# Scores in fp32, both parts of the rows in one product, the first query chunk by part, and the scales split elsewhere

### What does this kernel compute?

```python
x = x + matmul(fake_quant(layernorm(x)), fake_quant(ctx))      # 8 bits, K = 2048
h = layernorm(x)
q = (h @ Wq).reshape(b, s, 32, 64)                             # Wq 2048 x 2048
k, v = h @ Wkv                                                 # Wkv 2048 x 128: one head of keys and values
scores = einsum('bqhd,bkd->bhqk', q, k) / 8 + alibi, causal
x = x + einsum('bhqk,bkd->bqhd', softmax(scores), v).reshape(b, s, 2048) @ Wo
W = scales[g] * (nibble(qweight) - (nibble(qzeros)[g] + 1))    # 4-bit weights, groups of 128 rows
x = x + layernorm(x) @ W + bias
```

### Which lines change?

- The scores are one fp32 product of the query rows and of `k_pair`, in place of three fp32r products of split operands; neither is split any more.
- `xt` and `hd` hold their two parts side by side, so that the key/value product and the row sums multiply the upper weight by both parts in one product of 512 columns; VectorE adds the two halves. In the row sums' stage, TensorE's wait is split in two.
- The first chunk of the query product goes by part: the products by the weights' upper parts need no lower part and stand first. VectorE's lower part of granule 0 comes after the normalisation.
- The scales' upper part is written by ScalarE in the attention loop, their lower part by VectorE at its end; before, VectorE did both in the output product.
- ScalarE's queue loads the four quantisation parameters, in place of SyncE's.

```diff
 
         @block.sync
         def _(sp):
-            for i, p in enumerate((s1, z1, s2, z2)):
-                sp.dma_start(prm_row[0:1, i:i + 1], p.unsqueeze(0)).then_inc(prm_loaded, 16)
-
             sp.dma_start(resid[:, 0, :], x[0]).then_inc(x_loaded[0], 16)
...
-            def q_t_hi(u):
+            def q_t_out(u):
...
-                nc.scalar.activation(qt_hi[:, u % B], bank[:, QT_BANK, :].rearrange("p (t m) -> p t m", t=4),
-                                     ACT.Copy).then_inc(qt_hi_out, 1)
+                nc.scalar.activation(qt[:, u % B], bank[:, QT_BANK, :].rearrange("p (t m) -> p t m", t=4),
+                                     ACT.Copy).then_inc(qt_out, 1)
+
+            def upper_scales(h):
+                act.wait_ge(scales_loaded[h], 16 * (GROUPS // HALVES))
+                nc.scalar.activation(scale_hi[:, h], scale[:, h], ACT.Copy).then_inc(scale_hi_set, 1)
...
+            for i, p in enumerate((s1, z1, s2, z2)):
+                act.dma_start(prm_row[0:1, i:i + 1], p.unsqueeze(0)).then_inc(prm_loaded, 16)
...
                 upper_w(w)
             sqrt_of(3)
+            for g in range(4):
+                upper(1, g)
             act.wait_ge(wkv_loaded, 16)
             act.wait_ge(at_done, B)
             nc.scalar.activation(kv_hi_t, kv_raw[:], ACT.Copy).then_inc(kv_hi_set, 1)
-            for g in range(4):
-                upper(1, g)
...
+                if n in (2, 3):
+                    upper_scales(n - 2)
...
-            act.wait_ge(rs_done, 1)
-            nc.scalar.activation(rsum_t.bitcast(F32R), bank[:, 7, 0:B * P], ACT.Identity,
-                                 bias=one_row[:]).then_inc(rs_set, 1)
+            act.wait_ge(rs_sum, 1)
+            nc.scalar.activation(rsum_t.bitcast(F32R), rtmp, ACT.Copy).then_inc(rs_set, 1)
...
             colsums(1)
-            remainder_w(0)
             for n in range(NCH):
                 ins = first_residual(1, n)
             moments(1, ins)
             reciprocal_sd(3)
             normalise(1).then_inc(norm_set, 1)
-            remainder_w(1)
+            remainder_w(0)
             for g in range(4):
                 remainder(1, g)
-            remainder_w(2)
-            remainder_w(3)
+            for w in range(1, 4):
+                remainder_w(w)
             dve.wait_ge(kv_hi_set, 1)
...
-            nc.vector.tensor_copy(kv_t[:], bank[:, HEADS_BANK, 0:B * P]).then_inc(kv_out, 1)
+
+            link(nc.vector.tensor_copy(kv_t[:], bank[:, HEADS_BANK, 0:B * P]))
+            nc.vector.tensor_tensor(kv_t[:], bank[:, HEADS_BANK, B * P:2 * B * P], kv_t[:], ALU.add).then_inc(kv_out, 1)
             dve.wait_ge(vt_done, 1)
             nc.vector.tensor_copy(v_rows[:], bank[:, HEADS_BANK, B * P:B * P + B * DH].rearrange("p (b d) -> p b d", b=B)
                                   ).then_inc(v_out, 1)
-            dve.wait_ge(k_hi_set, 2)
-            for a in range(2):
-                half = slice(a * DH, (a + 1) * DH)
-                nc.vector.tensor_tensor(k_split[half, 1, :, a, :],
-                                        k_t[half, :].rearrange("p (b k) -> p b k", b=B),
-                                        k_split[half, 0, :, a, :].bitcast(F32),
-                                        ALU.subtract).then_inc(k_lo_set, 1)
-
-            def q_t_lo(u):
-                dve.wait_ge(qt_hi_out, u + 1)
-                nc.vector.tensor_tensor(qt_lo[:, u % B], bank[:, QT_BANK, :].rearrange("p (t m) -> p t m", t=4),
-                                        qt_hi[:, u % B].bitcast(F32), ALU.subtract).then_inc(qt_lo_out, 1)
+
+            def lower_scales(h):
+                dve.wait_ge(scale_hi_set, h + 1)
+                nc.vector.tensor_tensor(scale[:, h], scale[:, h], scale_hi[:, h], ALU.subtract).then_inc(scale_set, 1)
...
-                q_t_lo(ua)
                 remainder_w(4 * n + 2)
-                q_t_lo(ub)
...
                 probs_t_out(ub)
+                if n == 3:
+                    lower_scales(0)
+            lower_scales(1)
             heads_lo(UNITS - 1)
...
-            for h in range(HALVES):
-                remainder_w(W_O + 11 + h)
-                dve.wait_ge(scales_loaded[h], 16 * (GROUPS // HALVES))
-                link(nc.vector.tensor_copy(scale_hi[:, h], scale[:, h]))
-                nc.vector.tensor_tensor(scale[:, h], scale[:, h], scale_hi[:, h], ALU.subtract).then_inc(scale_set, 1)
-            remainder_w(W_O + 13)
+            for i in range(11, 15):
+                remainder_w(W_O + i)
             nibbles(0)
             second_residual(2, 0)
             second_residual(2, 1)
-            remainder_w(W_O + 14)
+            remainder_w(W_O + 15)
             dve.wait_ge(corr_hi, 1)
             nc.vector.scalar_tensor_tensor(out=corr_r[:], in0=corr_r[:].bitcast(F32), scalar=part_lo[:, 0:1],
                                            in1=corr, op0=ALU.mult, op1=ALU.add).then_inc(corr_split, 1)
-            remainder_w(W_O + 15)
             dve.wait_ge(scale_set, HALVES)
             ffn_upper(0)
...
 
+            dve.wait_ge(rs_done, 1)
+            link(nc.vector.tensor_scalar(rtmp, bank[:, 7, 0:B * P], one_row[:], None, ALU.add))
+            nc.vector.tensor_tensor(rtmp, bank[:, 7, B * P:2 * B * P], rtmp, ALU.add).then_inc(rs_sum, 1)
             dve.wait_ge(rs_set, 1)
-            link(nc.vector.tensor_scalar(rtmp, bank[:, 7, 0:B * P], one_row[:], None, ALU.add))
             nc.vector.scalar_tensor_tensor(out=rsum[:], in0=rsum_t, scalar=part_lo[:, 1:2], in1=rtmp,
                                            op0=ALU.mult, op1=ALU.add).then_inc(rs_out, 1)
...
 
+            def q_by_upper(w, b):
+
+                pe.wait_ge(w_hi_set, w + 1)
+                pe.wait_ge(lo_out, 4 * (b + 1))
+                if b == 1:
+                    pe.wait_ge(resid1, B * NCH)
+                for x_part in (xt_hi, xt_lo):
+                    for t in range(4):
+                        k = 4 * (w - W_Q) + t
+                        mm(bank[:, Q_BANK[b], :], x_part[:, k, b * P:(b + 1) * P],
+                           hi_slots[slot_of(w)][:, t * CH:(t + 1) * CH], start=k == 0 and x_part is xt_hi, stop=False)
+
+            def q_by_lower(w, b):
+                pe.wait_ge(w_lo_set, w + 1)
+                for t in range(4):
+                    k = 4 * (w - W_Q) + t
+                    ins = mm(bank[:, Q_BANK[b], :], xt_hi[:, k, b * P:(b + 1) * P],
+                             lo_slots[slot_of(w)][:, t * CH:(t + 1) * CH], start=False, stop=k == KT - 1)
+                if b == B - 1:
+                    ins.then_inc(w_used, 1)
+                elif k == KT - 1:
+                    ins.then_inc(q_done, 1)
+
             def q_granule(w, b):
                 n, kq = divmod(w - W_Q, 4)
                 pe.wait_ge(w_lo_set, w + 1)
-                if n == 0:
-                    pe.wait_ge(lo_out, 4 * (b + 1))
-                    if b == 1:
-                        pe.wait_ge(resid1, B * NCH)
-                elif kq == 0:
+                if kq == 0:
...
 
             def keys_values():
+
                 pe.wait_ge(kv_lo_set, 1)
                 pe.wait_ge(lo_out, 8)
                 pe.wait_ge(resid1, B * NCH)
                 for k in range(KT):
                     c = slice(k * P, (k + 1) * P)
-                    for left, right, first, last in ((kv_hi_t, xt_hi, True, False), (kv_hi_t, xt_lo, False, False),
-                                                     (kv_lo_t, xt_hi, False, True)):
-                        ins = mm(bank[:, HEADS_BANK, 0:B * P], left[:, c], right[:, k, :],
-                                 start=first and k == 0, stop=last and k == KT - 1)
+                    if k > 0:
+                        mm(bank[:, HEADS_BANK, 0:B * P], kv_lo_t[:, c], xt_hi[:, k, :], start=False, stop=False)
+                    ins = mm(bank[:, HEADS_BANK, :], kv_hi_t[:, c], xt[:, :, k, :], start=k == 0, stop=k == KT - 1)
+                    if k == 0:
+                        mm(bank[:, HEADS_BANK, 0:B * P], kv_lo_t[:, c], xt_hi[:, k, :], start=False, stop=False)
                 ins.then_inc(kv_done, 1)
 
...
+                    pe.wait_ge(k_set, 2)
                 else:
                     pe.wait_ge(score_out, u)
                 for t in range(PAIRS):
-                    for q_part, part, first, last in ((qt_hi, 0, True, False), (qt_hi, 1, False, False),
-                                                      (qt_lo, 0, False, True)):
-                        ins = mm(bank[:, SCORE_BANK + t // 2, (t % 2) * 2 * P:(t % 2 + 1) * 2 * P],
-                                 q_part[:, b, t, :], k_split[:, part, b].rearrange("p a k -> p (a k)"),
-                                 start=first, stop=last)
+                    ins = mm(bank[:, SCORE_BANK + t // 2, (t % 2) * 2 * P:(t % 2 + 1) * 2 * P],
+                             qt[:, b, t, :], k_pair[:, b].rearrange("p a k -> p (a k)"), start=True, stop=True)
                 ins.then_inc(score_done, 1)
 
...
```

(90 more changed lines are left out.)

### What did one profiled run look like?

One profiled execution on the slowest core, in us unless ns is written; L12 is line 12 of the kernel. 1 busy time (PEld: TensorE's weight loads), 2 busy tenths in 40 slices (PEclk: granted clock), 3 DMA queues, 4 the chain that ended last, 5 costly groups with the idle time before them and its releaser, 6 DMA issues.

```text
span 430.2 us, 4695 instructions
## 1 busy us (share of the span) xinstructions
PE 376.7 (88%) x1830; PEld 279.9 (65%) x1836; DVE 326.4 (76%) x364; ACT 220.5 (51%) x266; POOL 9.6 (2%) x43
## 2 busy tenths in 40 slices
PE   0285577866999999999999989999799999999996
PEld 0121232323888887877877867888578878888884
DVE  4699788769941594794784965599999899999922
ACT  2967988896243395386474645535505233444000
POOL 6000000000000000000000001000000000000000
PEclk9999898999799999999999999999989999999999
DMA  7999999994072394393537321997100000000022
GB/s 278 425 421 421 419 424 422 417 393 187 2 270 94 136 233 159 131 246 117 192 99 277 114 98 34 312 314 292 69 2 1 2 0 0 2 0 2 0 98 98
DMA packets 24273, 77.43 MB, mean 180 GB/s; under 512 B 1626, under 2 KB 1802, under 8 KB 19210
## 3 DMA queue, kind: packets, MB, share of 16 engines
q1 hardware_dynamic: 24092, 77.01, 49.4%
q10 hardware_dynamic: 160, 0.13, 0.1%
HBM read 74.91 MB, written 2.10 MB: 179 GB/s over the span
## 4 chain that ended last, share of the span: by engine, by line
PE 65%; DVE 16%; DMA 8%; ACT 7%; issue 3%; SPq 0%; DVEq 0%; ACTq 0%
PE bank L1128 20%; PE bank L1001 10%; PE bank L1002 10%; PE bank L1003 10%; DMA ctx_more<-in_ctx 5%; ACT q L415 4%; DVE w_lo L624 3%; PE bank L962 2%; PE bank L1063 2%; DMA raw<-in_L_attn_Wo 2%; PE bank L994 2%; DVE stats L594 2%; PE bank L1088 2%; DVE q L676 2%; PE bank L1076 1%
## 5 line engine op out<-in xcount | busy, mean ns | idle before, releaser
L624 DVE TENSOR_TENSOR w_lo<-raw,w_hi 128x2048 fp32r<-128x2048 f32 x29 | 66.2, 2286 | 11.8 <-ACT w_hi L437 11.7
L437 ACT ACTIVATE w_hi<-raw 128x2048 fp32r<-128x2048 f32 x29 | 55.4, 1914 | 37.3 <-DMA raw<-in_L_attn_Wo 15.5
L1001 PE MATMUL bank<-w_hi,xt_hi 128*128 128x512 f32 x128 | 52.5, 410 | 0.0
L962 PE MATMUL bank<-q,at 128*128 128x512 bf16 x122 | 34.9, 405 | 19.8 <-DVE q L676 18.9
L1002 PE MATMUL bank<-w_lo,xt_hi 128*128 128x512 f32 x128 | 50.4, 394 | 0.0
L1003 PE MATMUL bank<-w_hi,xt_lo 128*128 128x512 f32 x128 | 50.3, 393 | 0.0
L676 DVE TENSOR_SCALAR q<-q 128x2048 bf16<-128x2048 uint8 x32 | 38.5, 1219 | 7.2 <-ACT q L415 4.5
L1001 PE MATMUL bank<-w_hi,hd_hi 128*128 128x512 f32 x104 | 41.1, 396 | 0.0
L1002 PE MATMUL bank<-w_lo,hd_hi 128*128 128x512 f32 x104 | 40.5, 390 | 0.0
L1003 PE MATMUL bank<-w_hi,hd_lo 128*128 128x512 f32 x104 | 40.5, 390 | 0.0
L462 ACT ACTIVATE work<-work,neg_mx 128x128 f32<-128x128 f32 x64 | 24.8, 390 | 25.0 <-DVE neg_mx L795 24.9
(11 more groups left out here) (152 smaller groups left out, 652.1 us busy)
## 6 DMA issues: line engine op xcount, KB each, us to landing
raw<-in_ctx SPq DMA_DIRECT2D x16, 1024.0 KB, 18.0
ctx_more<-in_ctx SPq DMA_DIRECT2D x16, 1024.0 KB, 17.9
raw<-in_L_attn_Wq SPq DMA_DIRECT2D x16, 1024.0 KB, 5.5
raw<-in_L_attn_Wo SPq DMA_DIRECT2D x13, 1024.0 KB, 5.2
raw_fifth<-in_L_attn_Wo SPq DMA_DIRECT2D x3, 1024.0 KB, 7.5
resid<-in_x SPq DMA_DIRECT2D x2, 1024.0 KB, 11.7
scale<-in_L_ffn_scales SPq DMA_DIRECT2D x16, 128.0 KB, 6.2
packed<-in_L_ffn_qweight SPq DMA_DIRECT2D x2, 1024.0 KB, 7.5
```

The costliest lines, as they stand in the source:

```text
L437: nc.scalar.activation(hi_slots[s], raw_slots[s], ACT.Copy).then_inc(w_hi_set, 1)
L624: nc.vector.tensor_tensor(lo_slots[s], raw_slots[s], hi_slots[s].bitcast(F32), ALU.subtract).then_inc(w_lo_set, 1)
L962: mm(bank[:, 4 * b + n, :], at[:, k, b * P:(b + 1) * P], q16[:, i % 2, n * CH:(n + 1) * CH], start=start, stop=False)
L1001: mm(bank[:, out_bank, :], x_hi, hi[:, c], start=first, stop=False)
```

### What were the times without the change?

| | before |
|---|---|
| median of 3 runs | 431.39 us (430.06 to 432.17) |
| profiled execution, its own time | 432.08 us |
| span of the profile | 430.2 us |
| PE (TensorE matmul) busy | 376.7 us, 88% |
| DVE (VectorE) busy | 326.4 us, 76% |
| ACT (ScalarE) busy | 220.5 us, 51% |
| chain that ended last, by engine | PE 65%, DVE 16%, DMA 8%, ACT 7% |
| granted TensorE clock, 105 to 110 us and 110 to 115 us | 0.59 and 0.73 of full speed |
| granted TensorE clock, 310 to 318 us | 0.79 |
| granted TensorE clock, 115 to 295 us | 1.00 |

### What was predicted before the run?

TensorE was taken as the limit almost wherever the change acts; chunk -5.5, scores +2.5, scales' split -5.1, key/value product and row sums -1.3 gave -9.4 us, from 431.4 to 422.0 us; range 418 to 427.5 us, 8 times in 10.

### Did it help?

Change in run time: -1.5%.

| | before | changed |
|---|---|---|
| median | 431.46 us | 424.73 us (423.18 to 427.19) |
| ratio to before, 95% interval | | 0.985 (0.982 to 0.988) |
| profiled execution, its own time | 432.08 us | 425.28 us |
| span of the profile | 430.2 us | 423.4 us |

The account below looks back on a forecast made before the run.

Parts of the forecast that it names:

- The first chunk: First query chunk, from the zero-point product of batch row 1 on: ends about 5.5 us sooner.
- The rows: Normalised rows in the first query chunk: come some 1.1 us sooner, VectorE no longer putting a 2.20 us weight split first.
- twelve products of 0.23 us: First query chunk: the other 12 products, at 0.23 us, are 2.8 us drawn out of TensorE's later queue.
- the transposes with the products behind them: First query chunk: transposes, 3.92 us at a lowered clock, and the products right behind them become 1.5 us cheaper.
- the sum: Whole kernel: -5.5 + 2.5 - 5.1 - 1.3 = -9.4 us, from 431.4 to 422.0 us.
- The scores: Attention scores: four fp32 products take 1.75 us against 1.43, 0.3 us more for each of eight units, 2.5 us given back.
- The scales' split: Two casts and two subtractions leave the VectorE chain that starved TensorE; of those 7 us, 5.1 us are gained.
- the long wait: TensorE's longer stall behind a weight split: 3.0 us to be had by moving the split of the scales.
- the short one: TensorE's shorter stall behind a weight split: 1.1 us to be had by moving the split of the scales.
- 1 us of clock: Lowered clock behind TensorE's stall at the weight splits: 1 us to be had.
- The key/value product and the row sums: These two stages on TensorE: 0.5 us shorter together by fewer instructions.
- 0.8 us less standing around the row sums: TensorE at the row sums: 0.8 us less standing still for them.

### Why was the prediction right in direction and 2.7 us too good?

The main cause of the measured 6.7 us: the split of the scales no longer stands in VectorE's chain in the output product. With that part alone put back the kernel took 431.6 us, 0.999 of the time before (0.997 to 1.002); 6.2 us of the gain were gone. In the kernel before TensorE waited 3.0 us for a weight's lower part at 307 us, and the granted clock then was 0.66 from 310 to 315 us. In the changed kernel there is no such wait and the clock stays at 1.00; the output product is 5.0 us shorter. The second cause is the first query chunk by part: with its old order back the kernel took 428.0 us, 3.3 us more. Against both stand the scores, which made the kernel before 2.4 us slower when they alone were changed.

Point by point:

- The first chunk was forecast to end 5.5 us sooner, since products by upper parts fill the 3.9 us in which TensorE waited for the normalised rows, the transposes run at a better clock and the queue behind is shorter. It ended 5.2 us sooner. The rows came 0.9 us sooner (1.1 forecast), twelve products of 0.23 us left the queue (2.7 us), and the transposes with the products behind them took 1.4 us less (1.5 forecast). Of these 1.4 us the transposes gave only 0.3 us, as they now wait 1.18 us in the middle for VectorE, which splits a weight first. Before, the clock was granted at 0.50 from 106 to 112 us, and a product of 512 columns took 0.43 us there against 0.23 us later; now it is 1.00 throughout. The Trainium skill, TensorE: Matmul & The Clock Gate, "Wait — 56ns, not 53.3ns?", gives 426.7 ns for 512 columns at 1.2 GHz and 215.7 ns at 2.4 GHz. The trace agrees within 1% at the lower clock; at the full clock its fp32r products take about 6% longer.
- The step that failed: the sum carried these 5.5 us to the end undiminished, with no term for a wait that the earlier end would uncover. ScalarE wrote the second query rows only after the doubled keys, which two small transfers bring, had arrived. TensorE came to ask for those rows 5 us earlier than before, and waited 1.55 us. The slower of the keys' two transfers ran from 131.06 to 134.93 us, 3.87 us. In the kernel before these two took 2.0 us (median from issue to landing). With the query rows written ahead of the wait for the keys TensorE's wait was gone, its zero-point correction started 1.5 us sooner, and the kernel took 423.9 us, 1.6 us less than the changed kernel by the middle values, though the intervals of the two times just overlap.
- The scores were forecast at 0.3 us a unit, 2.5 us in all, from an fp32 product's 3.70 / 4 us. That was right: 0.29 us a unit, 2.4 us measured alone in the kernel before. Four products of 256 columns take 1.72 us, 0.43 us each, against 0.12 us for one in fp32r. The Trainium skill, FP8 and Floating Point Precision, "TensorE Precision Notes", counts four passes for true fp32; the trace agrees by its time, 0.43 / 4 = 0.11 us, while its records show two pieces for each such product. In the changed kernel cheaper products would give back less: with three fp32r products in place of each fp32 one, 1.5 of the 2.4 us came back as waits for VectorE.
- The scales' split was forecast at 5.1 us: 3.0 us of the long wait, 1.1 us of the short one, 1 us of clock. The total came out right with terms that were off, which is luck in part. The clock was worth 0.34 x 5 = 1.7 us, and the short wait at 247 us shrank only from 1.1 to 0.8 us. It hangs on VectorE's bias, maxima and softmax steps after the scores, which are all still there.
- The key/value product and the row sums were forecast to be 0.5 us shorter together; they are 0.1 and 0.2 us shorter. The forecast of 0.8 us less standing around the row sums missed. The wait of 0.7 us for their result went. But four products that used to stand ahead of the row sums now stand behind them, so TensorE reaches the row sums before the rows' lower parts are there, and waits 1.0 us. From the last stage's first transposes to the correction the gain is 0.3 us, where these two terms had asked for 1.3 us.

Together, between landmarks of the two profiled executions, which are 6.8 us apart where 9.4 us were forecast: 0.3 us of the chunk, 1.8 us between its end and the product after the second transposes of the query rows, 1.0 us at the row sums, less 0.5 us by which scores and scales came out better. That is 2.6 us; by the median times it is 2.7 us.

What stays open: whether and why the key transfer is slow. Four of the profiled kernels have both the new chunk order and the query rows behind the keys. TensorE waited in two of them (1.6 and 1.8 us) and not in the other two, so the mean cost isn't known better than by the 1.6 us that the run without this order gained. The next weights' load doesn't explain it by itself: it was issued 0.9 us behind the keys and came in at up to 407 GB/s in the changed kernel, whose keys took 2.9 us (median), and just so, at up to 412 and 408 GB/s, in the two executions whose keys took 2.0 us. Those two were timed on another chip than the other experiments; whether that is the reason was not tried. The move of the scales' split was never made alone in the kernel before, so how much of its worth needs the rest of the change isn't measured; 6.2 us and 3.3 us are each the loss of one part from the whole, and don't add up to it. The parameters' loads from another queue were not tried by themselves; the zero-point product starts within 0.04 us of before in the two profiles.

### What carries over to other kernels?

Find the engine chain that gates the stage after the one you speed up. With the scales' split in VectorE's chain in the output product, TensorE came to that stage 1.0 us sooner than in the kernel before and left it no sooner; only when 7 us of work that needed nothing late had been moved out of this chain did the time fall. When a stage ends 5 us earlier, look at every wait that used to be covered by it, small transfers and the engine order around them above all. A matrix product that costs TensorE more can still be part of a gain: the fp32 scores cost 2.4 us alone, and do without the split operands, in whose room, by the buffers' layout, the scales' upper part now lies early enough to be made in the attention loop.

### What did the runs show of the hardware?

- In the kernel before with fp32 scores alone, TensorE stood still for 2.7 us up to 311.5 us and for 1.4 us up to 316.0 us, and the granted clock stayed at 1.00 from 305 to 320 us. The single wait of 3.0 us of the kernel before was followed by 0.66 over the next five microseconds. So 4.1 us in two waits cost less than 3.0 us in one: 4.1 us against 4.7 us. Two waits are not enough for that: with the scales' split put back in the changed kernel TensorE waited 1.3 us up to 304.5 us and 3.0 us up to 310.5 us, and the clock was 0.66 from 310 to 315 us.
- The doubled keys, two transfers of 64 KB between places of on-chip memory, took 2.0 us from issue to landing (median) in four profiled executions, and 2.8 to 3.0 us in four others. In the changed kernel, one of the latter, they overlapped a load of 1 MB, but so they did in two of the executions with 2.0 us; what made them late was not isolated.
